# A fused norm, attention and expert layer on eight cores: x is also loaded transposed and centred by a product, every engine's order is written anew, and one subtraction goes to GpSimd

## The chip, the cores and the metric

One Trainium2 chip, all eight of its cores, one launch. Each core computes one of eight independent sequences with the same program and the same weights; the cores do not talk to each other. The time is the device time of the slowest core in microseconds, and the number compared is the median of several executions.

## The reference

Each core has one sequence x of 256 rows and 128 columns, in float32. It is normalised over its columns, and two branches of the normalised rows are added to x.

```python
xn = layernorm(x)                                   # (256, 128)
# attention, 8 heads of 128, chunks of 64 rows
q = rms_norm(xn @ Wq.T) * qk_gain;  k = rms_norm(xn @ Wk.T);  v = xn @ Wv.T
g = sigmoid(xn @ Wg.T + bg)                         # a decay for each head and row
scores = where(tril, q_chunk @ k_chunk.T / sqrt(128), -inf)
y = softmax(scores) @ v_chunk + q_chunk @ state     # state: decayed sum of k.T @ v of the chunks before
# expert choice: 8 experts, each takes its 64 best rows
probs = softmax(xn @ gate_w);  p, m = top_k(probs.T, 64)
ffn[m] += p * (gelu(xn[m] @ w1[e]) @ w2[e])
out = x + (y @ Wo.T) + bfloat16(ffn)
```

## The kernel before

The 256 rows are two tiles (t = 0, 1) of 128 rows, one row to a partition. The eight heads are two groups (g = 0, 1) of four. There is no loop over tiles at run time: the whole program is written out once for each engine, and four lists of names (`pe_steps`, `act_steps`, `dve_steps`, `pool_steps`) hold the order on TensorE, ScalarE, VectorE and GpSimd. Each finished step raises its engine's counter by one, and a step that needs another engine's result waits for that counter to reach the number of the named step. So an engine does its steps strictly in the written order, and whatever stands behind a waiting step waits too. GpSimd besides waits for each of its own steps before the next.

**Start.** SyncE issues all loads in one row: first `xs_in`, which is x by rows, with the small weights beside it (gate weights, bias, gain); then Wq of group 0 in two halves, Wk of group 0, Wq and Wk of group 1, then Wv and Wo for each group. VectorE takes mean and variance of each row (`st`, `mv`), subtracts the mean (`xc0`, `xc1`), TensorE transposes the two centred tiles (`xT0`, `xT1`), and ScalarE and VectorE copy them out of PSUM as `xT` (`cxT0`, `cxT1`). GpSimd makes `rstd` from the variance (`var`, `rstd`). xT is centred but not scaled; `rstd` is brought in later.

**Gates.** `logits` are four small products of xT with the gate weights. VectorE scales them by `rstd` (`lg`); a run of small steps on VectorE and ScalarE leads to `logg` (log of the decay gates) and `probs` (the experts' probabilities). GpSimd splits `logg` in three bfloat16 parts (`lp0`, `ll1`, `lp1`, `ll2`, `lp2`), from which TensorE sums decays with the constant matrices `later` and `whole` (`decayp`). TensorE also transposes `probs` (`pT`); they go to DRAM and come back spread over all partitions for the ranking.

**Projections.** Group 0 is projected in float32: `p00qa`, `p01qa` and `p00q`, `p01q` on the halves of Wq, `p00k`, `p01k` on Wk. Group 1 is projected in three products of split operands (`p10q` to `p11k`): a rounded high part (`wh1q`, `wh1k` on ScalarE, `hxT` for xT) and the rest (`wl1q`, `wl1k`, `lxT`, all three on VectorE). `N0` and `N1` are products of Wv and Wo. Then come the sums of squares (`s..`, on VectorE from squares `q..` of ScalarE, or on ScalarE alone by its accumulator), the inverse roots (`ra`, `rb`, `rn`), the scaled heads (`n..`), their transposes (`T..`) and copies (`c..`), the values (`V..`), the scores (`diag`), the softmax, and the ranking of the experts' rows (`r..`, 16 on VectorE), which ends in the one-hot matrices (`hot1`, `hot0`). From these the chosen rows are gathered (`gather`), go through w1 and w2 (`up`, `dn`), and are scattered back (`sc`). Two output products (`O10`, `O11`) end the program.

On TensorE the order at the start of the projections is `logits`, the six projections of group 0, `decayp`, `pT`, `N0`, and then the four split projections. `bank` in the rows is PSUM, whatever it holds.

Of the kernel before, what the change touches and what calls it, by code (L numbers as in the profile page):

```python
# [12 lines left out]
N_CORES = 8  # L13


def norm_attention_and_expert_choice_ffn_kernel(
    nc: bass.Bass,
    xs: bass.AP,
# [20 lines left out]
    HT = (xs.shape[1] - (H + E + H + 1)) // D  # L39
# [16 lines left out]
    def bc(ap, *shape):  # L56
# [3 lines left out]
    pe_steps = ["xT0", "xT1", "logits", "p00qa", "p01qa", "p00q", "p01q", "p00k", "p01k", "decayp", "pT", "N0",  # L60
# [4 lines left out]
    act_steps = ["cxT0", "hxT0", "hxT1", "gexp", "zexp", "zln", "s00q", "wh1q", "wh1k", "q01q", "q00k", "q01k", "cpT",  # L65
# [4 lines left out]
    dve_steps = ["heat", "st0", "st1", "mv0", "mv1", "xc0", "xc1", "cxT1", "causalb", "lxT1", "lxT0", "lg", "z",  # L70
                 "gmax", "zn", "gsh", "za", "gsum", "ginv", "logg", "slot", "probs", "wl1q", "wl1k", "s01q", "s00k",
# [6 lines left out]
    pool_steps = ["ident0", "ident", "mhalf", "causal0", "causal1", "causal2", "var", "rstd", "ev", "gain", "later0",  # L78
                  "xn1", "later", "whole0", "whole", "identb", "slot_i", "tie0", "lp0", "ll1", "lp1", "ll2", "lp2",
                  "tie1", "tie2", "AZ0", "AZ1", "xn0", "xnh", "xnl", "part0", "part1", "left1", "part2", "left2",  # L80
                  "part3"]
# [3 lines left out]
    with ExitStack() as ctx:  # L85
# [8 lines left out]

        xs_in = sb("xs_in", [P, HT * D + H + E + H + 1])
        x_in = xs_in[:, 0:HT * D].rearrange("p (t d) -> p t d", t=HT)
        small_in = xs_in[:, HT * D:]
# [25 lines left out]
        xc = sb("xc", [P, HT, D])  # L123
# [62 lines left out]
        load_x = sem("load_x")  # L186
# [45 lines left out]
        def _(sp):  # L232
            sp.dma_start(xs_in[:, :], xs).then_inc(load_x, 16)
# [34 lines left out]
        def _(pool):  # L268
# [14 lines left out]

            done("ident0", pool.memset(ident[:, :], 0.0))
            done("ident", pool.affine_select(out=ident[:, :], in_=ident[:, :], compare_op=ALU.not_equal, fill=1.0, base=0,
                                                         pattern=[[-1, P]], channel_multiplier=1))
            done("mhalf", pool.memset(mhalf[:, :], -0.5))
            done("causal0", pool.memset(causal[:, :], 0.0))
            done("causal1", causal_mask(0))
            done("causal2", causal_mask(1))  # L290
            pool.wait_ge(dve_step, dve_at["mv1"])
            done("var", pool.tensor_scalar(var[:, :], mv[:, :, 1], LN_EPS, 0.0, ALU.add, ALU.add))
            done("rstd", pool.tensor_tensor(rstd[:, :], var[:, :], bc(mhalf[:, :], P, HT), ALU.pow))
            done("ev", pool.tensor_scalar(ev[:, :], var[:, :], P * RMS_EPS, 0.0, ALU.mult, ALU.add))
            done("gain", pool.tensor_scalar(gain_c[:, :], gain_in, ROOT, 0.0, ALU.mult, ALU.add))
            done("later0", pool.memset(later[:, :], 0.0))
            pool.wait_ge(dve_step, dve_at["xc1"])
            done("xn1", pool.tensor_scalar(xn[:, 1, :], xc[:, 1, :], rstd[:, 1:2], 0.0, ALU.mult, ALU.add))
            done("later", pool.memset(later[C:P, 0:C], 1.0))
            done("whole0", pool.memset(whole[:, :], 0.0))  # L300
            done("whole", pool.memset(whole[0:C, :], 1.0))
# [715 lines left out]
```

## Time and profile before

| what | us |
|---|---|
| median of 3 executions | 51.44 (51.23 to 51.95) |
| the profiled execution | 51.81 |
| its slowest core (core 6), first to last instruction | 49.85 |
| spans of the other cores | 48.8 to 49.5 |

The profile shows one execution on its slowest core. Its span is 1.96 us shorter than the time that was measured for this execution; that part lies outside the trace. The time is that of the slowest of eight cores, so a step that is late on one core in one execution counts in full. In the rows, a busy time of TensorE counts matmuls that overlap, and a matmul in float32 shows as two passes (two entries for one call).

### The profile page before, as it was taken

The numbers are of one execution on the slowest core, as the hardware profiler recorded it, in microseconds if no ns is written. First come the engines' busy times: TensorE is split into PE (matmuls) and PEld (weight loads), VectorE is DVE, ScalarE is ACT, GpSimd is POOL, SyncE is SP. The second block draws the span as 40 slices with busy tenths as digits, with TensorE's granted clock in tenths as the row PEclk, the third lists the DMA queues.
The fourth block names the chain that finished last, engine by engine and source line by source line (L and its number), as shares of the span: only waits on it lengthen the run. The fifth ranks groups of instructions, "written<-read, shape, count | busy, mean of one in ns | idle before, by whom it ended". The sixth has DMA issues, their size and how long they took to land.

```text
span 49.9 us, 1306 instructions; the slowest of 8 cores (48.8 to 49.9 us)
## 1 busy us (share of the span) xinstructions
PE 42.2 (85%) x484; PEld 34.8 (70%) x484; DVE 34.5 (69%) x109; ACT 31.0 (62%) x108; POOL 10.7 (21%) x40
## 2 busy tenths in 40 slices
PE   0000699999999999999999999999999999999910
PEld 0000398854598769749995399987999999899900
DVE  0008567407999999999999999999939014393820
ACT  3600604099799799989999868600999973532000
POOL 3601877777887100000000000000000000000000
PEclk9999999999999999999999999999999999999999
DMA  0574999762000098998899999999300000000011
GB/s 0 118 109 143 219 337 271 268 256 77 0 2 5 0 279 161 365 253 145 312 385 220 355 325 243 352 325 404 122 0 13 0 0 0 0 0 13 0 52 53
DMA packets 3190, 7.71 MB, mean 155 GB/s; under 512 B 360, under 2 KB 1008, under 8 KB 3184
## 3 DMA queue, kind: packets, MB, share of 16 engines
q1 hardware_dynamic: 3184, 7.62, 52.4%
q8 instruction: 4, 0.07, 0.6%
q14 instruction: 2, 0.02, 0.1%
HBM read 7.48 MB, written 0.14 MB: 153 GB/s over the span
## 4 chain that ended last, share of the span: by engine, by line
PE 84%; DMA 6%; DVE 2%; ACT 1%; issue 0%
PE bank L398 11%; PE bank L432 8%; PE bank L356 7%; PE bank L340 7%; PE bank L361 7%; PE bank L439 7%; DMA xs_in<-xs 6%; PE bank L345 6%; PE bank L336 5%; PE bank L372 4%; PE bank L387 4%; PE bank L350 4%; PE bank L381 2%; PE bank L392 2%; PE bank L458 2%; PE bank L446 2%
## 5 line engine op out<-in xcount | busy, mean ns | idle before, releaser
L765 DVE SCALAR_TENSOR_TENSOR ahead<-probs_row,probs,tie 128x256 bf16<-128x256 f32 x16 | 6.8, 481 | 0.0
L398 PE MATMUL bank<-vS,AT 128*128 128x128 f32 x48 | 6.2, 278 | 0.0
L617 ACT ACTIVATE ex<-bank,neg_max 128x64 f32<-128x64 f32 x16 | 4.4, 371 | 2.5 <-DVE neg_max L770 2.5
L398 PEld LDWEIGHTS bank<-vS,AT 128*128 128x128 f32 x48 | 5.7, 192 | 0.1
L744 DVE TENSOR_TENSOR qk<-bank,rn 128x512 f32<-128x512 f32 x8 | 5.0, 681 | 0.0
L452 PE MATMUL bank<-ident,xc 128*128 128x128 f32 x1 | 0.5, 476 | 4.9 <-DVE xc L805 4.9
L356 PE MATMUL bank<-ident,qk 128*128 128x128 f32 x32 | 4.4, 276 | 0.0
L356 PEld LDWEIGHTS bank<-ident,qk 128*128 128x128 f32 x32 | 3.7, 141 | 0.8 <-DVE qk L744 0.5
L591 ACT ACTIVATE junk<-bank 128x128 bf16<-128x128 f32 x12 | 3.2, 283 | 1.4 <-PE bank L340 1.4
L361 PE MATMUL bank<-wvo,xT 128*128 128x512 f32 x8 | 4.0, 606 | 0.0
L432 PE MATMUL bank<-picked,w_in 128*64 128x64 f32 x128 | 4.0, 223 | 0.0
L432 PEld LDWEIGHTS bank<-picked,w_in 128*64 128x64 f32 x128 | 3.8, 138 | 0.0
L340 PE MATMUL bank<-wqk_in,xT 128*128 128x256 f32 x8 | 3.8, 652 | 0.0
L439 PE MATMUL bank<-w_in,sq 128*64 128x128 f32 x64 | 3.7, 273 | 0.0
L617 ACT ACTIVATION_READ_ACCUMULATOR ex<-bank,neg_max 128x1 f32 x16 | 3.7, 235 | 0.0
L452 PEld LDWEIGHTS bank<-ident,xc 128*128 128x128 f32 x1 | 0.2, 182 | 4.9 <-DVE xc L805 4.9
L439 PEld LDWEIGHTS bank<-w_in,sq 128*64 128x64 f32 x64 | 3.5, 137 | 0.0
L586 ACT ACTIVATE sq<-bank 128x512 f32<-128x512 f32 x5 | 2.9, 600 | 0.7 <-PE bank L336 0.3
L740 DVE TENSOR_REDUCE ssq<-sq 128x4 f32<-128x512 f32 x5 | 3.1, 673 | 0.0
L345 PE MATMUL bank<-wqk_hl,xT_hl 128*128 128x512 f32 x12 | 3.0, 402 | 0.0
L340 PEld LDWEIGHTS bank<-wqk_in,xT 128*128 128x128 f32 x8 | 2.6, 336 | 0.5
L601 ACT ACTIVATE vS<-bank,rstd 128x512 f32<-128x512 f32 x4 | 2.6, 687 | 0.4 <-PE bank L361 0.4
(166 smaller groups left out, 93.0 us busy)
## 6 DMA issues: line engine op xcount, KB each, us to landing
w_in<-w SPq DMA_DIRECT2D x8, 512.0 KB, 12.8
probs_row<-probs_dram SPq DMA_DIRECT2D x2, 512.0 KB, 5.9
wqk_in<-wk_T SPq DMA_DIRECT2D x2, 256.0 KB, 5.8
wv_in<-wv SPq DMA_DIRECT2D x2, 256.0 KB, 7.4
wo_in<-wo_T SPq DMA_DIRECT2D x2, 256.0 KB, 7.5
wqk_in<-wq_T SPq DMA_DIRECT2D x2, 128.0 KB, 4.0
wqk_in<-wq_T SPq DMA_DIRECT2D x1, 256.0 KB, 5.5
xs_in<-xs SPq DMA_DIRECT2D x1, 140.5 KB, 3.2
```

What stands on the lines that cost most here:

```text
L340: return pe.matmul(PJ[0][t]["q"][:, cols], xT[:, t * P:(t + 1) * P], wqk_in[:, 0, cols], start=True, stop=True)
L345: mm = pe.matmul(PJ[g][t][w][:, :], xT_hl[:, a, rows], wqk_hl[:, wi, b, cols], start=(n == 0), stop=(n == 2))
L356: mm = pe.transpose(TB[g][t][w][:, h * P:(h + 1) * P], qk[:, g, t, "qk".index(w), h * P:(h + 1) * P], ident[:, :])
L361: return pe.matmul(V_B[t][g][:, :], xT[:, t * P:(t + 1) * P], wvo[:, g * GW:(g + 1) * GW], start=True, stop=True)
L398: mm = pe.matmul(OB[dst], AT[:, g, h, blk, :], vS[:, src, g * G + h, :], start=(first and h == 0), stop=(last and h == G - 1))
L432: mm = pe.matmul(UPB[i][rows, f * P + j * K:f * P + (j + 1) * K], w1_in[:, e, o:o + C], picked[:, e * K:(e + 1) * K], start=True, stop=Tru ...
L439: mm = pe.matmul(YB[i][j * K:(j + 1) * K, :], hid_T[:, i, f, j * K:(j + 1) * K], w2_in[:, 2 * i + j, f, :], start=(f == 0), stop=(f == FT ...
L591: ins = act.activation(junk[:, g, t, c + h, :], PJ[g][t][w][:, h * P:(h + 1) * P], ACT.Square, accum_out=ssq[:, g, t, c + h:c + h + 1])
L617: ins = act.activation(ex[:, g, n, :], DB[g][:, n * C:(n + 1) * C], ACT.Exp, bias=neg_max[:, g, n:n + 1], accum_out=ssum[g][:, n:n + 1])
L740: return dve.reduce_sum(ssq[:, g, t, cols], sq[:, g, t, cols, :], AX.X)
L744: return dve.tensor_tensor(qk[:, g, t, w, :].rearrange("p (h d) -> p h d", h=G), PJ[g][t][name][:, :].rearrange("p (h d) -> p h d", h=G), ...
L765: return dve.scalar_tensor_tensor(out=ahead[:, t, e, :], in0=probs_row[:, e, :], scalar=probs[:, t, e:e + 1], in1=tie[:, t, :], op0=ALU.su ...
```

## The change

x is loaded twice: once transposed, with the small weights beside it (`xts_in`, 140.5 KB, as large as `xs_in` was), as the first load; and once by rows (`x_in`, 128 KB), as the third load, between the two halves of Wq. The transposed tile is centred by a product with a constant matrix `cent` (1 - 1/128 on the diagonal, -1/128 elsewhere), which GpSimd builds at the start. So `xT0` and `xT1` no longer depend on VectorE; `xc0` and `xc1` are gone. Mean and variance are still taken from x by rows, now from the third load, and `rstd`, `lg` and all that follows hang on them. GpSimd makes `xn` straight from x, the mean and `rstd`.

`wl1k` moves from VectorE to GpSimd. `s00q` becomes a square on ScalarE and a sum on VectorE, like the others. All four orders are laid out anew. In the first part TensorE has `p00qa` ahead of `logits`, `pT` ahead of `decayp`, and `p11q` behind `T00q`; later `diag0` stands ahead of `ends0`, `turn0` and `cross1` ahead of `diag1`, `W1` ahead of `gather`.

```diff
-            sp.dma_start(xs_in[:, :], xs).then_inc(load_x, 16)
+            sp.dma_start(xts_in[:, :], xts).then_inc(load_xt, 16)
...
                 sp.dma_start(wqk_in[:, 0, cols], wq_T[:, cols]).then_inc(load_q0[half], 16)
+                if half == 0:
+                    sp.dma_start(x_in[:, :, :], x).then_inc(load_x, 16)
...
+            def centred(t):
+                return pe.matmul(XT_B[t], cent[:, :], xT_in[:, t * P:(t + 1) * P], start=True, stop=True)
...
-            pe.wait_ge(dve_step, dve_at["xc0"])
-            pe.wait_ge(pool_step, pool_at["ident"])
-            done("xT0", pe.transpose(XT_B[0], xc[:, 0, :], ident[:, :]))
-            pe.wait_ge(dve_step, dve_at["xc1"])
-            done("xT1", pe.transpose(XT_B[1], xc[:, 1, :], ident[:, :]))
+            pe.wait_ge(pool_step, pool_at["cent"])
+            pe.wait_ge(load_xt, 16)
+            done("xT0", centred(0))
+            done("xT1", centred(1))
             pe.wait_ge(act_step, act_at["cxT0"])
+            pe.wait_ge(load_q0[0], 16)
+            done("p00qa", project_half(0, 0))
             pe.wait_ge(dve_step, dve_at["cxT1"])
...
+            pe.wait_ge(dve_step, dve_at["probs"])
+            for t in range(HT):
+                mm = pe.transpose(PT_B[:, t * P:(t + 1) * P], probs[:, t, :], ident[:, :])
+            done("pT", mm)
+            pe.wait_ge(pool_step, pool_at["later"])
...
             pe.wait_ge(act_step, act_at["decaye"])
+            pe.wait_ge(pool_step, pool_at["wl1k"])
             done("p10k", project_split(1, 0, "k"))
...
+            pe.wait_ge(act_step, act_at["cV01"])
             pe.wait_ge(pool_step, pool_at["xnl"])
             done("gather", gather())
```

SyncE's first loads stand so in the program before:

```order
L233 DMA xs_in<-xs 128x281
L246 DMA wqk_in<-wq_T 128x256 x2
L247 DMA wqk_in<-wk_T 128x512
L242 DMA wqk_in<-wq_T 128x512
L242 DMA wqk_in<-wk_T 128x512
L237 DMA wv_in<-wv 128x512
```
and so now:

```order
L234 DMA xts_in<-xts 128x281
L247 DMA wqk_in<-wq_T 128x256
L249 DMA x_in<-x 128x256
L247 DMA wqk_in<-wq_T 128x256
L250 DMA wqk_in<-wk_T 128x512
L243 DMA wqk_in<-wq_T 128x512
L243 DMA wqk_in<-wk_T 128x512
```
x by rows has the place that the second half of Wq had, and every load behind it comes one load of 128 KB later.

VectorE from the arrival of x to the scaled logits `lg`, before (`mv` is mean and variance, `xc` the centred rows):

```order
L798 BN_STATS stats<-xs_in 128x6 [waits load_x]
L799 BN_STATS stats<-xs_in 128x6
L801 BN_AGGR mv<-stats 128x2 [waits dve_step]
L803 BN_AGGR mv<-stats 128x2 [waits dve_step]
L805 TENSOR_SCALAR xc<-xs_in,mv 128x128 [waits dve_step]
L807 TENSOR_SCALAR xc<-xs_in,mv 128x128 [waits dve_step]
L809 COPY xT<-bank 128x128 [waits pe_step]
L811 CAST causal_b<-causal 128x512 [waits pool_step]
L813 TENSOR_TENSOR xT_hl<-xT,xT_hl 128x128 [waits act_step]
L815 TENSOR_TENSOR xT_hl<-xT,xT_hl 128x128
L819 TENSOR_TENSOR lg<-bank,rstd 128x32 [waits pool_step,pe_step]
```
and now, from the copy of xT to `lg`, with the first step behind it:

```order
L807 COPY xT<-bank 128x128 [waits pe_step]
L809 BN_STATS stats<-x_in 128x6 [waits load_x]
L810 BN_STATS stats<-x_in 128x6
L812 BN_AGGR mv<-stats 128x2 [waits dve_step]
L814 BN_AGGR mv<-stats 128x2 [waits dve_step]
L817 TENSOR_TENSOR lg<-bank,rstd 128x32 [waits pe_step,pool_step]
L820 TENSOR_TENSOR xT_hl<-xT,xT_hl 128x128 [waits act_step]
```
The two subtractions are gone, the copy of xT stands ahead of the statistics, and the statistics read `x_in`. A little later on the same engine, from `logg` (written from VectorE's `zl` and `zn`; its row comes first) to the sums of squares, now:

```order
L834 TENSOR_TENSOR logg<-zl,zn 128x16 [waits act_step]
L836 CAST slot<-slot_i 128x64 [waits pool_step]
L837 TENSOR_TENSOR xT_hl<-xT,xT_hl 128x128
L839 TENSOR_REDUCE gsum<-ge 128x2
L841 RECIPROCAL ginv<-gsum 128x2 [waits dve_step]
L747 TENSOR_REDUCE ssq<-sq 128x4 [waits act_step] x2
L847 TENSOR_TENSOR probs<-ge,ginv 128x16 [waits dve_step]
L849 TENSOR_TENSOR wqk_hl<-wqk_in,wqk_hl 128x512 [waits act_step]
L747 TENSOR_REDUCE ssq<-sq 128x4 [waits act_step] x2
```
Two of the sums of squares (`ssq`) stand ahead of `probs`; before, `probs` came two rows behind `logg` and all sums of squares behind the subtractions on Wq and Wk.

GpSimd from the first part of `logg` (`loggp`) on, before (`logl` is what is left of it, `tie` a constant for the ranking, `AT` a tile that is cleared):

```order
L306 CAST loggp<-logg 128x2x8 [waits dve_step,pool_step]
L307 TENSOR_TENSOR logl<-logg,loggp 128x16 [waits pool_step]
L308 CAST loggp<-logl 128x2x8 [waits pool_step]
L309 TENSOR_TENSOR logl<-logl,loggp 128x16 [waits pool_step]
L310 CAST loggp<-logl 128x2x8 [waits pool_step]
L281 AFFINE_SELECT tie<-tie 128x256 [waits pool_step] x2
L313 MEMSET AT 64x4x2x64 [waits pool_step]
```
and now:

```order
L309 CAST loggp<-logg 128x2x8 [waits dve_step,pool_step]
L310 TENSOR_TENSOR logl<-logg,loggp 128x16 [waits pool_step]
L311 MEMSET whole 64x128 [waits pool_step]
L312 TENSOR_SCALAR xn<-x_in,mv,rstd 128x128 [waits pool_step]
L313 CAST loggp<-logl 128x2x8 [waits pool_step]
L314 TENSOR_TENSOR logl<-logl,loggp 128x16 [waits pool_step]
L315 CAST loggp<-logl 128x2x8 [waits pool_step]
L316 MEMSET later 64x64 [waits pool_step]
L317 CAST xn_h<-xn 128x256 [waits pool_step]
L319 TENSOR_TENSOR wqk_hl<-wqk_in,wqk_hl 128x512 [waits act_step,pool_step]
L284 AFFINE_SELECT tie<-tie 128x256 [waits pool_step]
```
Two clearings and half of `xn` stand between the parts of `logg` and the end of `later`, for which TensorE's `decayp` waits; `xn_h` and the subtraction on Wk (`wqk_hl`) follow ahead of `tie`.

## Rows read from the trace of the kernel before

**Rows 1.** The page, busy tenths of TensorE in 40 slices of the span.

```profile
PE   0000699999999999999999999999999999999910
```
**Rows 2.** The chain that ended last, in order of time: start, duration, what.

```profile
0.75 3.18 DMA xs_in<-xs
...
4.65 0.20 DVE xc L805
...
4.89 0.49 PE bank L452
...
5.41 0.29 ACT xT L629
...
6.06 1.00 PE bank L458 x4
7.06 3.60 PE bank L340 x8
...
13.63 0.89 PE bank L350 x8
14.53 2.80 PE bank L345 x12
```
**Rows 3.** Busy time by stage: stretch, length, then each engine, PEclk, DMA share, GB/s.

```profile
6.06:13.63 7.57, 7.57 (x26) 5.22 (x27) 4.66 (x18) 4.24 (x17) 6.01 (x21) 1.00 0.67 204
13.63:33.51 19.88, 19.88 (x204) 16.04 (x203) 19.67 (x66) 16.84 (x62) 2.20 (x8) 1.00 0.80 232
```
**Rows 4.** Timeline, all engines: start, duration, engine, line, operation.

```profile
5.16 0.42 PE L454 MATMUL bank<-ident,xc 128*128 128x128 f32 x1
...
5.21 0.72 POOL L293 TENSOR_TENSOR rstd<-var,mhalf 128x2 f32<-128x2 f32 x1
...
7.10 0.19 DVE L819 TENSOR_TENSOR lg<-bank,rstd 128x32 f32<-128x32 f32 x1 [0.32 <-PE bank L458]
...
8.45 0.17 DVE L837 TENSOR_TENSOR logg<-zl,zn 128x16 f32<-128x16 f32 x1
...
8.76 0.60 DVE L839 CAST slot<-slot_i 128x64 f32<-128x64 int32 x1
8.78 0.52 POOL L304 MEMSET tie<- 128x512 f32 x1
...
9.37 0.20 POOL L306 CAST loggp<-logg 128x16 bf16<-128x16 f32 x1
...
10.49 0.20 POOL L310 CAST loggp<-logl 128x16 bf16<-128x16 f32 x1
...
12.84 1.86 DVE L740 TENSOR_REDUCE ssq<-sq 128x4 f32<-128x512 f32 x3
13.04 0.37 POOL L315 TENSOR_SCALAR xn<-xc,rstd 128x128 f32<-128x128 f32 x1
...
13.95 0.68 POOL L317 TENSOR_TENSOR xn_l<-xn,xn_h 128x256 f16<-128x256 f32 x1
```
**Rows 5.** Second half of Wq: its issue on core 1; issue to landing on cores 3, 6, 1.

```profile
1.65 0.42 SPq L246 DMA_DIRECT2D wqk_in<-wq_T  x1
wqk_in<-wq_T SPq DMA_DIRECT2D x1, 128.0 KB, 2.9
wqk_in<-wq_T SPq DMA_DIRECT2D x1, 128.0 KB, 5.1
wqk_in<-wq_T SPq DMA_DIRECT2D x1, 128.0 KB, 5.6
```
**Rows 6.** First load of Wo, issued at 4.0: issue to landing, cores 6 and 5.

```profile
wo_in<-wo_T SPq DMA_DIRECT2D x1, 256.0 KB, 7.4
wo_in<-wo_T SPq DMA_DIRECT2D x1, 256.0 KB, 8.3
```
**Rows 7.** Projections on Wk of group 0, cores 6 and 4: ns minimum, median, maximum; starts.

```profile
L336 PE MATMUL bank<-wqk_in,xT x4: 593/868/1061, 10.5 to 12.7; 128*128 128x512 f32 x4
L336 PE MATMUL bank<-wqk_in,xT x4: 592/592/592, 9.5 to 10.8; 128*128 128x512 f32 x4
```

More of the change, by code:

```diff
@@ L57, in bc @@
         return ap.broadcast_to(list(shape))
-    pe_steps = ["xT0", "xT1", "logits", "p00qa", "p01qa", "p00q", "p01q", "p00k", "p01k", "decayp", "pT", "N0",
[4 rows of a table removed]
-    act_steps = ["cxT0", "hxT0", "hxT1", "gexp", "zexp", "zln", "s00q", "wh1q", "wh1k", "q01q", "q00k", "q01k", "cpT",
[4 rows of a table removed]
-    dve_steps = ["heat", "st0", "st1", "mv0", "mv1", "xc0", "xc1", "cxT1", "causalb", "lxT1", "lxT0", "lg", "z",
-                 "gmax", "zn", "gsh", "za", "gsum", "ginv", "logg", "slot", "probs", "wl1q", "wl1k", "s01q", "s00k",
[6 rows of a table removed]
[L78 to L81, printed above, removed]
+    pe_steps = ["xT0", "xT1", "p00qa", "logits", "p01qa", "p00q", "p01q", "p00k", "p01k", "pT", "decayp", "N0",
[4 rows of a table added]
+    act_steps = ["cxT0", "hxT1", "hxT0", "gexp", "zexp", "zln", "q00q", "q01q", "wh1q", "wh1k", "q00k", "q01k",
[4 rows of a table added]
+    dve_steps = ["heat", "causalb", "cxT1", "st0", "st1", "mv0", "mv1", "lg", "lxT1", "gmax", "z", "gsh", "zn", "za",
[7 rows of a table added]
+    pool_steps = ["cent0", "later0", "causal0", "cent", "causal2", "AZ0", "mhalf", "causal1", "ident0", "tie0",
+                  "ident", "whole0", "var", "rstd", "xn0", "slot_i", "ev", "gain", "lp0", "ll1", "whole", "xn1",
+                  "lp1", "ll2", "lp2", "later", "xnh", "wl1k", "tie1", "part0", "identb", "part1", "left1", "part2",
+                  "AZ1", "tie2", "left2", "part3", "xnl"]
     pe_at, act_at, dve_at, pool_at = ({name: n + 1 for n, name in enumerate(steps)}
@@ L307, in _ @@
             done("ll1", pool.tensor_tensor(logl[:, 0, :, :], logg[:, :, :], loggp[:, :, 0, :], ALU.subtract))
+            done("whole", pool.memset(whole[0:C, :], 1.0))
+            done("xn1", pool.tensor_scalar(xn[:, 1, :], x_in[:, 1, :], mv[:, 1, 0:1], rstd[:, 1:2], ALU.subtract, ALU.mult))
             done("lp1", pool.tensor_copy(loggp[:, :, 1, :], logl[:, 0, :, :]))
@@ L459, in _ @@
             done("logits", mm)
-            pe.wait_ge(load_q0[0], 16)
-            done("p00qa", project_half(0, 0))
             done("p01qa", project_half(1, 0))
@@ L475, in _ @@
             done("decayp", mm)
-            pe.wait_ge(dve_step, dve_at["probs"])
-            for t in range(HT):
-                mm = pe.transpose(PT_B[:, t * P:(t + 1) * P], probs[:, t, :], ident[:, :])
-            done("pT", mm)
+            pe.wait_ge(load_vo[0][1], 16)
             pe.wait_ge(load_vo[0][0], 16)
-            pe.wait_ge(load_vo[0][1], 16)
             done("N0", value_weights(0))
@@ L640, in _ @@
             act.wait_ge(pe_step, pe_at["p00q"])
-            done("s00q", squares_accum(0, 0, "q"))
+            done("q00q", squares(0, 0, "q"))
+            act.wait_ge(pe_step, pe_at["p01q"])
+            done("q01q", squares(0, 1, "q"))
             act.wait_ge(load_qk[1][0], 16)
@@ L858, in _ @@
                                                    in1=r0[:, 0, 0, :], op0=ALU.mult, op1=ALU.mult))
+            dve.wait_ge(pe_step, pe_at["N0"])
+            done("cN0", dve.tensor_copy(wvo[:, 0 * GW:1 * GW], N_B[0][:, :]))
+            dve.wait_ge(dve_step, dve_at["ra00"])
+            done("rb00", dve.scalar_tensor_tensor(out=rb[:, 0, 0, :], in0=ssq[:, 0, 0, :], scalar=ev[:, 0:1],
+                                                   in1=ra[:, 0, 0, :], op0=ALU.add, op1=ALU.mult))
             dve.wait_ge(act_step, act_at["r001"])
@@ L1006 @@
     shared = {name: np.ascontiguousarray(a) for name, a in shared.items()}
-    maps = [{"xs": np.ascontiguousarray(np.concatenate([x[b].reshape(T // P, P, D).transpose(1, 0, 2).reshape(P, -1), small],
-                                                       axis=1)), **shared} for b in range(N_CORES)]
+    maps = [{"xts": np.ascontiguousarray(np.concatenate([x[b].T, small], axis=1)),
+             "x": np.ascontiguousarray(x[b].reshape(T // P, P, D).transpose(1, 0, 2)), **shared} for b in range(N_CORES)]
     nc = bacc.Bacc("TRN2", target_bir_lowering=False, num_devices=1)
```

271 lines of the change are left out of this document (128 added, 143 removed), and 29 rows, old and new, of tables (act_steps, dve_steps, pe_steps).

## The prediction, made before the changed kernel ran

> **What bounds the kernel now.** I read the busy strip of the page first. TensorE does nothing for the first tenth of the span and is then at nine tenths or more in nearly every slice up to the last [rows 1]. The table by stage sharpens this: from 6.06 to 33.51 us, where the gather begins, TensorE has no gap at all, and VectorE has 0.2 us of idle time in the 19.88 us from 13.63 on [rows 3]. So two engines are full there. The chain that ended last says what stands ahead of that: the load of x, which lands at 0.75 + 3.18 = 3.93, then VectorE up to the centred rows (4.85), the transpose, ScalarE's copy, and from 6.06 an unbroken row of products [rows 2]. Two lessons: time can be won ahead of 6.06, where TensorE waits; and whatever makes TensorE wait behind 6.06 is added to the end, since there is no gap that could take it up.
>
> I fix one point on TensorE for the whole argument: the start of `N0`, at 13.63 [rows 2]. From there to the end of the span it is 49.85 - 13.63 = 36.22 us, and with the 1.96 us outside the trace the time is N0 + 38.2. Everything below asks when `N0` can start.
>
> **The head of TensorE.** The product with `cent` waits for the first load alone; the constant is built by GpSimd's first four steps, some 0.3 us each [rows 4], before 2 us. It starts at 3.95 instead of 4.89 [rows 2]. It is dearer than the transpose, as a float32 product is two passes where the transpose is one: the first transpose took 0.49 and the second ended 0.20 later, at 5.16 + 0.42 = 5.58 [rows 2, 4]. So the first product ends at 3.95 + 0.49 + 0.21 = 4.65, the second 0.42 later, at 5.07. ScalarE's copy of 0.29 [rows 2] and two hops end at 4.98, and there `p00qa` starts. It lasts 0.9 (3.60 for four [rows 2]) and covers the wait of `logits` for VectorE's copy of the second tile, which ends at 5.4. Before, the row of products began at 6.06; the work in it is the same. So TensorE alone would be 1.08 us earlier, with `N0` at 12.55. That is the gain that the change can have, and it holds only if nothing that `N0` stands behind is later than 12.55.
>
> **x by rows.** Mean and variance now wait for the third load. The trace has a load in just that place, of the same 128 KB: the second half of Wq, issued at 1.65. From issue to landing it took 2.9 us on core 3, 5.1 on core 6 and 5.6 on core 1, the other cores lying between [rows 5]. So x by rows lands at 4.55, 6.75 and 7.25 there, against 3.93 on core 6 before. Call this X. The chain from it, from rows of before:
> - statistics to `rstd`: x landed at 3.93 and `rstd` ended at 5.21 + 0.72 = 5.93 [rows 2, 4], 2.00; `lg` starts at X + 2.05.
> - `lg` to the end of `logg`: 7.10 to 8.62 [rows 4], 1.52, and 0.20 for `lxT1`, which now stands between (a step of that size is 0.20 in the chain [rows 2]): X + 3.77.
> - `lp0` to `lp2`: 9.37 to 10.69, 1.32; a small step of GpSimd comes every 0.28 (four steps from 9.37 to 10.49 [rows 4]). Now `whole`, `xn1` and `later` stand in this row: 0.28 + 0.45 + 0.28, `xn1` by 0.37 and the hop behind it [rows 4]. With a hop of 0.1 ahead: X + 6.2.
> - `decayp` and its hop, 0.2: **N0 = X + 6.4.**
>
> `probs`, for which `pT` waits, comes a little sooner: behind `logg` stand four small steps (0.7), two sums of 0.62 (1.86 for three [rows 4]) and itself, X + 5.9. Before, all this was hidden: `lp2` was done at 10.69, and TensorE, with `decayp` and `pT` between, came to `N0` at 13.63. That cover is gone. By this chain `N0` starts at 10.95 on core 3 (where TensorE then sets it), 13.15 on core 6 and 13.65 on core 1. So on a core with a late x the new wait eats half of the head's gain, or all of it: 13.65 is where core 6 stood before.
>
> **The weights.** 128 KB more lie ahead of every load from the second half of Wq on. The stage behind 6.06 moved 204 GB/s on average [rows 3], so they cost 0.6 us. Wo of group 0, for which `N0` waits too, was issued at 4.0 and landed 7.4 later on core 6 and 8.3 on core 5 [rows 6]: 11.4 and 12.3, now 12.0 and 12.9. So core 5 has `N0` no earlier than 12.9.
>
> **wl1k on GpSimd.** It takes a step of 512 columns from VectorE, and `s00q` as a sum (0.62 [rows 4]) gives one back. From `wl1q` on VectorE has some 1.3 us less to do, since one subtraction and one sum no longer stand there. That full stretch starts at X + 5.9, 12.65 for core 6; before, the sums began at 12.84 [rows 4] behind two subtractions of about their size, so it started at some 11.5: later by 1.1, shorter by 1.3. So it stays level with TensorE at the one-hots and isn't the new bound; I count up to 0.2 for the first scaled head, which now comes after `cN0`. On GpSimd the nearest rows are the subtraction for `xn_l`, 256 columns in 0.68, and a small step of 0.20 [rows 4]: 0.002 us a column, so 1.2 for 512. It starts behind `xn_h` at X + 6.7 and ends at X + 7.9; `p10k` behind `N0` (0.89) and `p10q` (a quarter of 2.80 [rows 2]) wants it at X + 8.0. So 1.2 is hidden with nothing to spare. The bounds: 0.6, if GpSimd did as well as VectorE, and 2.4, if float32 in all three operands costs double the float16 of the row.
>
> One rule speaks against this move. In the trace VectorE's little `slot` cast took 0.60 and ended 0.06 after GpSimd's clearing of `tie` (8.78 to 9.30) [rows 4]: it stood still while GpSimd wrote. The Trainium skill, SBUF — State Buffer, "SBUF: two separate sides", says that the two engines share a pair of ports which one instruction holds to its end, and that VectorE operations with two inputs in SBUF are held up too while GpSimd reads SBUF. By that rule `wl1k` would hold up `ra00` until it ends, some 0.2 us more for the first transposes; by the row alone, nothing. My sum leaves it out.
>
> **The rest of the order.** Behind `N0` the same products follow; the swaps (`diag0` ahead of `ends0`, `cross1` ahead of `diag1`, `W1` ahead of `gather`) move waits of ScalarE and VectorE, not work. `W1` and `gather` both wait for `hot0`, the new wait for `cV01` has the 2 us of `O00` and `O01` as cover, and behind `gather` the tail is as before. I cost it at nothing, and at 0.2 either way for the range.
>
> **Sum.** On core 1's landing the time is 13.65 + 38.2 = 51.85, on core 6's 51.35, on core 5's by the weights 51.1, and where all is early 12.55 + 38.2 = 50.75. The slowest of eight cores counts, and two of eight had a landing over 6.7, so most executions will have one such core. I take core 6's value and half of the small extras: **51.5**. The profiled execution of before was itself 0.37 above the median, since its slowest core had the latest first load; with the new bound on the third load this lateness no longer counts, so I scale nothing.
>
> **Rivals.**
> (1) *The head's gain in full.* If x by rows lands by 6.1 on all eight cores, TensorE sets `N0`, at 12.55 or a little less: 50.4 to 50.9. For it: five of eight landings in this trace were under 5.5. Against: it must hold on the slowest core, and the weights of core 5 too.
> (2) *Slower: `wl1k` is late.* If it takes 2.4 instead of 1.2 on GpSimd, `p10k` waits 1.1 us in the full stretch, and the time is 52.6; it decides from 1.3 on. GpSimd holds the ports then too. Against it is the linear scale of the two rows.
> (3) *The clock does not move along.* The same product took up to 1061 ns and then 593 on core 6, while on core 4 all four took 592 [rows 7]: the first products run at the lower of the two levels (1.2 and 2.4 GHz), although the granted clock reads 1.00 in both stages [rows 3], and the rise came at another time on another core. If it stays where it was on core 6, half of the 1.08 is lost: N0 at 13.09, 51.3. It changes nothing where x is later.
>
> **How the numbers follow.** Forecast (x by rows or the weights set `N0`, 51.0 to 51.9): 0.6. Rival 1: 0.2, rival 2: 0.12, rival 3: 0.08. A difference under 2% (1.03 us) can hardly be told from no change here, so faster is below 50.41 and slower above 52.47. Faster: a bit over half of rival 1, 0.13. Slower: most of rival 2 and a landing behind 7.8 us, 0.12. Within: 0.75. The range 50.6 to 52.3 leaves out the low end of rival 1 and the top of rival 2.
>
> **What would show it.** After the change, TensorE's first product at about 3 to 4 us and `p00qa` some 1.0 behind it; then a gap on TensorE ahead of `pT` or `decayp`, whose releaser is VectorE or GpSimd, in cores where x by rows lands behind 6 us; `N0` at X + 6.4; no gap ahead of `p10k`. The forecast is wrong if the third load lands early on every core, or if a wait shows up behind `N0` that the old order did not have.

## The result and the profile after

| what | before | after |
|---|---|---|
| median, us | 51.33 (51.11 to 51.95, 4 runs) | 52.31 (52.19 to 54.07, 4 runs) |
| profiled execution, us | 51.81 | 52.42 |
| span of its slowest core (core 6), us | 49.85 | 50.30 |

The ratio of after to before is 1.017, with a 95% interval of 1.011 to 1.024: slower, by a little less than the 2% below which I had called it no change. All ratios here leave out executions over 1.5% above the fastest of their kernel and those in which one half of the chip was over 1% longer at a lower clock, while the medians count all; for two experiments too few were left for a ratio, and there I compare the cores of the profiled execution.

The chain that ended last, on core 6 after the change (start, duration, what), shows where the time went. It answers to [rows 2].

```profile
1.64 4.84 DMA x_in<-x
...
7.70 0.73 POOL rstd L303
...
9.80 0.22 ACT zl L648
10.36 0.23 POOL loggp L309
10.67 0.22 POOL logl L310
10.94 0.21 POOL whole L311
11.25 0.81 POOL xn L312
12.12 0.62 POOL loggp L313
12.81 0.23 POOL logl L314
13.09 0.21 POOL loggp L315
13.55 0.23 PE bank L485 x3
14.20 1.13 DVE ra L856
15.34 0.60 DVE wvo L859
16.28 0.25 DVE rb L870
16.53 0.61 DVE qk L751
17.18 0.66 PE bank L367 x4
```
Before, the chain ran through TensorE from 6.06 on. Now it is x by rows, landing at 1.64 + 4.84 = 6.48, then the statistics, the gates, and GpSimd's row, and TensorE joins for good only at 17.18, with the first transpose of a scaled head (`T00q`). What TensorE waited for until then stands in its waits (engine, tile, line, releaser: total, times, longest):

```profile
PE bank L347 <- POOL mhalf L294: 3.2, 1, 3.2
PE bank L485 <- POOL later L316: 1.0, 1, 1.0
PE bank L481 <- DVE probs L847: 0.5, 1, 0.5
```
The first is the wait for the first load, which the view puts down to a GpSimd step that ended shortly before. The other two are new: 1.5 us in which TensorE had the projections behind it and stood ahead of `pT` and `decayp`.

The timeline of core 6 has the prices of the steps in question (start, duration, engine, line):

```profile
3.20 1.19 PE L347 MATMUL bank<-xts_in,cent 128*128 128x128 f32 x4 [3.20 <-POOL mhalf L294]
4.33 1.22 PE L351 MATMUL bank<-wqk_in,xT 128*128 128x256 f32 x2
...
8.53 0.92 POOL L304 TENSOR_SCALAR xn<-x_in,mv,rstd 128x128 f32<-128x128 f32 x1
...
11.98 0.68 DVE L849 TENSOR_TENSOR wqk_hl<-wqk_in,wqk_hl 128x512 fp32r<-128x512 f32 x1
...
13.35 0.15 POOL L316 MEMSET later<- 64x64 bf16 x1
...
13.71 1.14 PE L361 MATMUL bank<-wo_in,wv_in 128*128 128x128 f32 x8
...
14.04 1.27 POOL L319 TENSOR_TENSOR wqk_hl<-wqk_in,wqk_hl 128x512 fp32r<-128x512 f32 x1
...
16.45 1.28 DVE L751 TENSOR_TENSOR qk<-bank,rn 128x512 f32<-128x512 f32 x2
```

Most telling are the eight cores side by side: spans, and what x by rows took from issue (at 1.64) to landing on the longest and the shortest.

```profile
core 0: 49.2 us, clock 1.000
...
core 6: 50.3 us, clock 1.000
```
```profile
x_in<-x SPq DMA_DIRECT2D x1, 128.0 KB, 4.8
x_in<-x SPq DMA_DIRECT2D x1, 128.0 KB, 3.8
```
The first of these is core 6, the second core 0: 1.09 us apart in landing (6.48 and 5.39), 1.06 apart in span. Taken over all eight cores, x by rows lands at 5.39 to 6.48, and the span less that landing is 43.82 to 43.94. So the end hangs on this one load, with a fixed chain behind it. (On core 7 the chain that ended last starts with the second half of Wq instead, which landed at 7.65; its distance to x agrees by chance.) Before, the span less the landing of the *first* load was 45.8 to 46.2 on all cores, with landings of 2.91 to 3.93.

### The profile page after: what moved, and what is told of

It is laid out like the page before. It is cut to its first block, busy times and chain, and to the rows that moved or that the text cites. A ratio compares the mean times of both kernels' runs of the same rounds, so it can differ in the third digit from the quotient of the medians.

```text
span 50.3 us, 1307 instructions; the slowest of 8 cores (49.2 to 50.3 us)
## 1 busy us (share of the span) xinstructions
PE 43.1 (86%) x486; PEld 34.8 (69%) x486; DVE 34.0 (68%) x107; ACT 30.2 (60%) x101; POOL 13.8 (28%) x43
## 4 chain that ended last, share of the span: by engine, by line
PE 62%; DVE 11%; DMA 10%; POOL 7%; issue 2%; SPq 2%; ACT 1%; POOLq 0%
PE bank L409 11%; DMA x_in<-x 10%; PE bank L443 8%; PE bank L367 8%; PE bank L372 7%; PE bank L450 7%; PE bank L383 4%; PE bank L398 4%; DVE ra L856 2%; PE bank L392 2%; PE bank L457 2%; PE bank L361 2%; PE bank L403 2%; PE bank L415 2%; POOL xn L312 2%
## 5 line engine op out<-in xcount | busy, mean ns | idle before, releaser
L351 PE MATMUL bank<-wqk_in,xT 128*128 128x256 f32 x8 | 4.5, 692 | 0.0
L347 PE MATMUL bank<-xts_in,cent 128*128 128x128 f32 x4 | 1.2, 454 | 3.2 <-POOL mhalf L294 3.2
L747 DVE TENSOR_REDUCE ssq<-sq 128x4 f32<-128x512 f32 x6 | 3.9, 672 | 0.0
L347 PEld LDWEIGHTS bank<-xts_in,cent 128*128 128x128 f32 x4 | 0.9, 322 | 3.2 <-POOL mhalf L294 3.2
L398 PEld LDWEIGHTS bank<-qT,kT 128*128 128x128 f32 x16 | 2.0, 191 | 1.1 <-DVE sinv L927 0.6
## 6 DMA issues: line engine op xcount, KB each, us to landing
xts_in<-xts SPq DMA_DIRECT2D x1, 140.5 KB, 2.3
```

What stands on the lines that cost most here:

```text
L351: return pe.matmul(PJ[0][t]["q"][:, cols], xT[:, t * P:(t + 1) * P], wqk_in[:, 0, cols], start=True, stop=True)
L398: mm = pe.matmul(XB[g][:, h * P:(h + 1) * P], kT[:, g, h, 0:P], qT[:, g, h, P:T], start=True, stop=True)
L747: return dve.reduce_sum(ssq[:, g, t, cols], sq[:, g, t, cols, :], AX.X)
```

## The experiments

Theory: x by rows, being the third load, sets the end, and GpSimd's row makes the chain behind it longer. Rivals: the new orders cost the time; `wl1k` on GpSimd does; the added traffic does. In the table, "landing" is that of the load on which the span hangs by the theory, in the profiled execution. Each ratio is to executions of the kernel before that ran beside that kernel (their medians are 51.33 to 51.74), so it is not the quotient of two medians of the table.

| kernel | median, us | ratio, 95% | landing, us | span less landing |
|---|---|---|---|---|
| after | 52.31 | 1.017 [1.011, 1.024] | x, 5.4 to 6.5 | 43.8 to 43.9 |
| x alone | 53.25 | 1.022 [1.013, 1.030] | x, 5.3 to 7.4 | 44.3 to 44.6 |
| orders alone | 51.08 | 0.991 [0.987, 0.995] | first load, 2.8 to 3.2 | 45.4 to 45.7, core 0: 46.5 |
| one load more | 51.78 | 1.007 [1.003, 1.012] | first load, 2.8 to 3.5 | 45.9 to 46.3 |
| x second | 52.72 | 1.026 [1.020, 1.032] | first half of Wq, 4.8 to 6.6 | 43.9 to 44.2 |
| x from ScalarE | 52.53 | 1.017 [1.004, 1.029] | see below | |
| GpSimd's row freed | 52.09 | 1.008 [1.003, 1.012] | x, 5.4 to 6.5 | 43.5 to 43.6 on six cores |
| wl1k back | 52.73 | too few | x, 5.6 to 6.2 | 43.8 to 44.1 |
| row freed, wl1k back | 53.04 | too few | x, 5.1 to 6.0 | 43.3 to 43.6 on six cores |
| orders alone, wl1k back | 51.78 | 1.000 [0.996, 1.004] | first load, 2.9 to 4.2 | 45.3 to 46.4 |
| variance by a product | 54.32 | 1.053 [1.047, 1.058] | | |
| the same, mean on ScalarE | 53.07 | 1.024 [1.017, 1.032] | | |
| orders alone, TensorE heated | 52.03 | 0.993 [0.987, 0.999] | | |

**The two halves.** *x alone*: the old orders, with only what the second load needs.

```diff
-            sp.dma_start(xs_in[:, :], xs).then_inc(load_x, 16)
+            sp.dma_start(xts_in[:, :], xts).then_inc(load_xt, 16)
...
+                if half == 0:
+                    sp.dma_start(x_in[:, :, :], x).then_inc(load_x, 16)
```


> The old orders with the change of x alone: x transposed first, x by rows third, centred by a product, no step moved but the copy of xT, which stands ahead of the statistics; wl1k stays on VectorE. Theory (the late landing of x by rows sets the end, whatever the order): x lands at 5.4 to 6.5 us, in the old GpSimd row the parts of logg end some 7.2 us behind it, N0 starts about 7.6 behind it, and the time is 52.0 to 52.6, as slow as the whole change. Rival (the new orders and wl1k on GpSimd cost the time): TensorE's earlier head is kept and the time is 50.3 to 51.0.

*Orders alone*: the new orders and `wl1k` on GpSimd, with x loaded and centred as before.

```diff
-            sp.dma_start(xts_in[:, :], xts).then_inc(load_xt, 16)
+            sp.dma_start(xs_in[:, :], xs).then_inc(load_x, 16)
...
+            done("xT0", pe.transpose(XT_B[0], xc[:, 0, :], ident[:, :]))
```


> The new orders, with wl1k on GpSimd and s00q as a sum, but x as before: one load by rows, first, centred on VectorE and transposed. Theory (landing of x): nothing waits for a late load, TensorE starts its projections at 5.8 to 6.1 us as before, and the time is 51.0 to 51.6, like before. Rival (orders and wl1k): 52.0 or more.

The second load alone makes the kernel 2.2% slower, and its median lies above the 52.0 to 52.6 expected; the orders alone make it 0.9% faster. The rival that the orders cost the time falls. The slowest core of the orders alone, core 0, hangs not on its first load but on its second: the first half of Wq landed at 5.91, and the span is 43.6 more.

**The traffic.** Before, with one load more in the third place, which nothing reads.

```diff
+                if half == 0:
+                    sp.dma_start(more_in[:, :], xs[:, 0:HT * D]).then_inc(load_more, 16)
```


> The kernel before with one load of 128 KB more in the third place, into a tile that nothing reads. It prices the traffic of the second copy of x alone: no step waits for it but the end of the program. Theory (the copy costs where it is waited for, not as traffic): 0 to 0.4 us, 51.4 to 52.0, ratio 1.000 to 1.008, the added time being that of the second half of Wq that lands later. Rival (traffic delays the weights, and these the end): 0.8 us or more, ratio over 1.015.

It costs 0.7%, 0.3 to 0.4 us: the traffic has a price, but a third of what x alone costs. The rest comes with the wait for it. Where the 0.7% arise the profiled execution does not show: behind the first load its spans are those of before.

**Which load stands third.** x by rows ahead of Wq:

```diff
+            sp.dma_start(x_in[:, :, :], x).then_inc(load_x, 16)
             for half in range(2):
...
-                if half == 0:
-                    sp.dma_start(x_in[:, :, :], x).then_inc(load_x, 16)
```


> The whole change with x by rows loaded second instead of third, ahead of both halves of Wq. Theory (the end is 43.9 us behind the landing of x by rows): x lands at 3.7 to 4.8 instead of 5.4 to 6.5, its chain would end at 48.7 at the latest, TensorE instead waits for the first half of Wq, which lands at 5.4 to 6.5, and then sets the end: 50.8 to 51.6. Rival (orders and wl1k): the time stays within 0.3 of 52.2.

The expectation failed, in a useful way. x by rows now lands at 3.3 to 4.9, but TensorE waits for the first half of Wq, which is third. On core 4:

```profile
PE bank L350 <- DMA wqk_in<-wq_T: 2.2, 1, 2.2
```
The span less the landing of that half of Wq is again 43.9 to 44.2 on all cores. Next, x by rows issued by ScalarE at its start:

```diff
-                if half == 0:
-                    sp.dma_start(x_in[:, :, :], x).then_inc(load_x, 16)
...
+            act.dma_start(x_in[:, :, :], x).then_inc(load_x, 16)
```


> The whole change, but x by rows is issued by ScalarE at its start instead of as the third load of SyncE, so it no longer waits for its turn in that row. Theory (the landing of x by rows sets the end): from that landing to the end of the span it stays 43.9 us, as long as TensorE does not become the bound first. If x by rows lands by 4.5 on every core, the time is 50.2 to 51.0. If the transfers share the same engines and it lands as before at 5.4 to 6.5, the time is that of the whole change, 52.0 to 52.5. In both cases the span of each core is its landing plus 43.9. Rival (the new orders or wl1k cost the time): 52.0 to 52.5 also where x lands early.

x by rows now lands at 3.6 to 4.4 on every core, and yet the time is that of the whole change. My first case is refuted (a landing by 4.5 did not give 50.2 to 51.0), and the law of 43.9 us from x does not hold where x is early. The chain of core 2, the slowest, and the loads of Wq's halves on cores 2 and 5 (KB each, median us to landing) show what took its place:

```profile
1.17 5.28 DMA wqk_in<-wq_T
6.45 0.14 issue
6.58 1.19 PE bank L349 x2
```
```profile
wqk_in<-wq_T SPq DMA_DIRECT2D x2, 128.0 KB, 5.2
wqk_in<-wq_T SPq DMA_DIRECT2D x2, 128.0 KB, 3.2
```
On core 2 the first half of Wq landed at 6.45, its span is 50.5, 44.0 more; on core 5 it landed at 4.17, and the span is 48.8. Three loads are wanted early now, and on the worst core the one that came last set the time. Nor does the head's gain show where all three come early: on core 5 (3.42, 4.17 and 3.76) the span is that of the fastest core before, 48.8. There VectorE's statistics stand behind its copy of xT, which waits for TensorE's products, and `rstd` ends at 6.90, 3.1 behind x instead of 2.0.

**GpSimd's row.** `xn1` and the two clearings moved out of the row, and `decayp` waiting for `lp2`:

```diff
-            done("xn1", pool.tensor_scalar(xn[:, 1, :], x_in[:, 1, :], mv[:, 1, 0:1], rstd[:, 1:2], ALU.subtract, ALU.mult))
...
+            done("xn1", pool.tensor_scalar(xn[:, 1, :], x_in[:, 1, :], mv[:, 1, 0:1], rstd[:, 1:2], ALU.subtract, ALU.mult))
...
-            pe.wait_ge(pool_step, pool_at["later"])
+            pe.wait_ge(pool_step, pool_at["lp2"])
```


> The whole change, but on GpSimd the clearings whole and later stand ahead of var and xn1 stands behind lp2, so the parts of logg follow each other; decayp waits for lp2. Theory (the chain from x through GpSimd to decayp sets N0): the row from lp0 to the last part shrinks from 3.1 to 1.3 us, N0 is then set by probs and pT at 6.4 behind the landing instead of 7.4, and the time falls by 0.8 to 1.1, to 51.1 to 51.5. Rival (wl1k on GpSimd, which holds VectorE's first ra for 1 us, sets the end): wl1k is still there, and the time stays within 0.3 of 52.2.

By the span less the landing it gives 0.3 us of the hoped-for 1.0, and the time, 52.09, is that of the rival. TensorE has a new wait, for `wl1k` (waits of TensorE, then the timeline of core 6):

```profile
PE bank L356 <- POOL wqk_hl L319: 0.8, 1, 0.8
```
```profile
11.29 1.36 POOL L316 TENSOR_SCALAR xn<-x_in,mv,rstd 128x128 f32<-128x128 f32 x1
...
13.19 1.27 POOL L319 TENSOR_TENSOR wqk_hl<-wqk_in,wqk_hl 128x512 fp32r<-128x512 f32 x1
13.34 1.15 DVE L856 SCALAR_TENSOR_TENSOR ra<-r 128x8 f32<-128x8 f32 x1
```
`ra00` works on 8 columns and took 1.15, ending as `wl1k` did. That is where the 0.3 come from: `wl1k` ends 8.5 behind the landing of x instead of 8.8, `ra00` with it, and the span is shorter by as much. On core 7 `wl1k` was nearly over when `ra00` came, which took 0.23, and the span is landing + 43.0. (On core 5 it is 44.0, as TensorE waited 0.8 us for the second half of Wq.) Then `wl1k` alone back on VectorE:

```diff
-            done("wl1k", pool.tensor_tensor(wqk_hl[:, 1, 1, 1 * GW:2 * GW], wqk_in[:, 1, 1 * GW:2 * GW],
+            done("wl1k", dve.tensor_tensor(wqk_hl[:, 1, 1, 1 * GW:2 * GW], wqk_in[:, 1, 1 * GW:2 * GW],
```


> The whole change with wl1k back on VectorE, behind wl1q; nothing else is moved. Theory (the landing of x by rows and GpSimd's row ahead of decayp set the start of N0): that start stays at the landing of x by rows + 7.4; behind it ra00 no longer stands still for 1.0 us but VectorE has 0.6 us more of subtraction ahead of its sums, so the time moves by less than 0.3 us: 52.0 to 52.4. Rival (wl1k on GpSimd is what costs): 51.3 to 51.8, the span 0.5 to 1.0 us shorter for the same landing.

The span less the landing is unchanged, as the theory had it: GpSimd's hold of `ra00` costs as much here as the subtraction does on VectorE. (The median, 52.73, is above the 52.0 to 52.4 expected; the executions reach from 51.67 to 53.36.) Both edits together:

```diff
-            pe.wait_ge(pool_step, pool_at["later"])
+            pe.wait_ge(pool_step, pool_at["lp2"])
...
-            pe.wait_ge(pool_step, pool_at["wl1k"])
+            pe.wait_ge(dve_step, dve_at["wl1k"])
```


> The whole change with both of GpSimd's costs taken away: xn1 and the two clearings do not stand between the parts of logg, decayp waits for lp2, and wl1k is back on VectorE. Theory: freeing the row alone gave 0.35 us of the 1.0 it should give, because wl1k on GpSimd then held ra00 and TensorE waited for it; with that gone too, the first transpose of the split projections comes at 16.4 instead of 16.95 and the span is the landing of x by rows + 43.0 to 43.3, the time 51.4 to 51.8. Rival (VectorE's full stretch behind probs is the bound whatever GpSimd does): landing + 43.5 or more, 51.9 to 52.2.

On six cores the span is landing + 43.3 to 43.6, some 0.5 less than after, at or just above the expected 43.0 to 43.3; two of the six lie nearer the rival's 43.5 or more. On the two others weights were late: 44.0 on core 3, and 46.0 on core 5, where Wk of group 0 landed at 10.7 and TensorE waited 1.4 us for it. The times missed: of four executions one, 51.62, lies in the 51.4 to 51.8 expected, and the others took 53.0 or more. So two costs on GpSimd are real, but half a microsecond in all.

**wl1k where x is early.** The orders alone, with `wl1k` back on VectorE (the same edit as above):

```diff
-            pe.wait_ge(pool_step, pool_at["wl1k"])
+            pe.wait_ge(dve_step, dve_at["wl1k"])
```


> The orders alone (x by rows first, as before the change), with wl1k back on VectorE. It prices wl1k on GpSimd where no wait for x covers it. In the run of the orders alone wl1k ended ahead of p10k and ra00 stood still for nothing, so the theory has the spans within 0.2 us for the same landing of the first load: landing + 45.3 to 45.7, time 50.8 to 51.4. Rival (the move to GpSimd is what the new orders gain by): 0.5 us more, 51.5 to 51.9.

Here the rival was right: the whole gain of the orders alone, 0.9%, is gone. VectorE on core 7 of the orders alone, from the sums to the scaled heads, and on core 6 with `wl1k` back:

```profile
11.82 1.28 DVE L738 TENSOR_REDUCE ssq<-sq 128x4 f32<-128x512 f32 x2
13.11 0.20 DVE L851 SCALAR_TENSOR_TENSOR ra<-r 128x8 f32<-128x8 f32 x1
...
14.42 1.28 DVE L742 TENSOR_TENSOR qk<-bank,rn 128x512 f32<-128x512 f32 x2
```
```profile
11.59 0.89 DVE L844 TENSOR_TENSOR wqk_hl<-wqk_in,wqk_hl 128x512 fp32r<-128x512 f32 x1
12.39 1.26 DVE L735 TENSOR_REDUCE ssq<-sq 128x4 f32<-128x512 f32 x2
13.67 0.17 DVE L851 SCALAR_TENSOR_TENSOR ra<-r 128x8 f32<-128x8 f32 x1
...
14.83 1.28 DVE L739 TENSOR_TENSOR qk<-bank,rn 128x512 f32<-128x512 f32 x2
```
With x early, `wl1k` on GpSimd is over just as `ra00` comes, and VectorE is 0.4 us ahead at the scaled heads. By the ratio of 1.000, known to 0.4%, nothing else in the new orders gains.

**The change without its third load.** The variance from the transposed tile itself: ScalarE squares it and TensorE sums it by a product, and x by rows goes behind the first Wv and Wo.

```diff
+                mm = pe.matmul(VAR_B[:, t:t + 1], sx[:, t * P:(t + 1) * P], invd[:, :], start=True, stop=True)
+            done("varp", mm)
...
+                mm = pe.matmul(MEAN_B[:, t:t + 1], xT_in[:, t * P:(t + 1) * P], invd[:, :], start=True, stop=True)
+            done("means", mm)
```


> The change without its late load: the variance comes from the centred transposed tile itself (ScalarE squares it, TensorE sums the squares by a product with a column of 1/128), the mean by such a product shortly before pT, so that x by rows is wanted only for xn and the residual; it is loaded behind the first Wv and Wo. GpSimd's row is freed and wl1k is on VectorE as in the run that takes away both of GpSimd's costs. Theory (only the wait for a third load made the change slower): two loads are then wanted early, as before the change, and the head's gain shows: p00qa at 4.3 on most cores, rstd at 7.0, logg at 8.5, N0 at 11.1 to 12.0, set by TensorE or by Wo, which landed between 9.3 and 12.3 in the run of the orders alone. The time is 50.1 to 50.9, ratio 0.975 to 0.99. Rival (the product with cent, the new orders or the squares cost more than the head gives back): 51.2 or more.

This missed the top of its range by 3.4 us. One cause is a wait that I had made myself (waits of VectorE, core 7): the copy of the mean, written ahead of `wl1q`, waits for a product that TensorE does only behind all projections.

```profile
DVE mean L853 <- PE bank L483: 2.3, 1, 2.3
```
So the mean went to ScalarE, and `wl1k` to GpSimd:

```diff
-            done("mean", dve.tensor_copy(mean[:, :], MEAN_B))
...
+                done(f"xsum{t}", act.activation(junk[:, 0, 0, t, :], x_in[:, t, :], ACT.Copy, scale=1.0 / D,
+                                                accum_out=mean[:, t:t + 1]))
```


> The run with the variance by a product, without what I hold for its faults: the mean comes from ScalarE (a copy of x by rows with a running sum, twice, behind cV10), so neither TensorE makes it nor VectorE waits for it ahead of wl1q; wl1k is on GpSimd behind lp2. Theory (the earlier variant lost 2.3 us of VectorE to the wait for the mean and 0.35 to 0.5 us of TensorE to its product): the wait for the scaled heads and that for decay_e ahead of the split projections are gone, the first transpose comes 3.1 to 3.5 us behind N0, and N0 at 11.9 to 12.6, later where the clock rises late; time 50.9 to 51.6, ratio 0.985 to 1.0. Rival (the change's early start is worth nothing, since TensorE works at the lower clock level until the same time, and the small products are simply added): 51.8 to 52.6.

2.9% of the ratio came back, but it is still slower than before, beyond even the rival's range. The early start is there on core 6, `p00qa` at 4.16 instead of 5.0, and yet `N0` starts at 11.57 there, against 11.62, 11.87 and 12.10 on the three fastest cores of the orders alone: the products for the variance (5.17 to 5.89) and somewhat slower `logits` use the 0.84 us up, and `p01qa` starts at 6.74, against 6.72 on core 7 of the orders alone. On all eight cores 0.5 us more lie behind the first scaled head `n00q` (34.4 from its start to the end, 33.9 in the orders alone). The slowest core has a loss of its own. Passes over 512 columns on cores 6 and 7 (ns minimum, median, maximum; first and last start):

```profile
L345 PE MATMUL bank<-wqk_in,xT x4: 592/592/637, 9.4 to 10.8; 128*128 128x512 f32 x4
L345 PE MATMUL bank<-wqk_in,xT x4: 677/1061/1061, 10.8 to 13.3; 128*128 128x512 f32 x4
```
Core 7 had the first half of Wq at 5.39 and TensorE's clock at the lower level almost to the end of the projections. Its span is 50.9, that of core 6 48.8. What of the 0.5 is due to ScalarE's sums and what to `xn`, which now falls into the ranking, I have not separated.

**The clock.** The orders alone, with products of zeros on TensorE from 0.98 us on:

```diff
+            pe.wait_ge(dve_step, dve_at["heat"])
+            warm(26)
             pe.wait_ge(dve_step, dve_at["xc0"])
```


> The orders alone, with 26 bfloat16 products of a tile of zeros on TensorE between 0.95 us and the first transpose at 4.15, into a bank that is free then. It asks whether the head is bound by the clock level. In all runs so far the float32 projections of group 0 ran at the lower level (1061 for a pass over 512 columns) until some time between 8.3 and 13 us, whether they began at 4.3 or at 6.0, and at 592 behind it. If work from 0.95 on brings the rise forward by some 3 us, N0 comes at 10.5 to 11.3 where Wo is there, and the end 0.5 to 1.2 us sooner: 50.0 to 50.7, ratio 0.97 to 0.985. If products of zeros do not move the rise, 50.8 to 51.4, ratio 0.988 to 0.998, or 0.2 more where they delay the first transpose.

On cores 4 and 6 the rise came ahead of the first projection. On core 1 it did too, but TensorE then waited until 6.38 for the first half of Wq, and after two passes and `logits` it was at the lower level again (granted clock 0.55 from 7 to 9 us). On the other five cores the first pass wholly at the higher level starts at 8.9 to 13.1 us, against 10.0 to 12.1 in the orders alone. Passes over 256 columns on cores 4 and 5:

```profile
L341 PE MATMUL bank<-wqk_in,xT x8: 379/379/462, 5.3 to 7.3; 128*128 128x256 f32 x8
L341 PE MATMUL bank<-wqk_in,xT x8: 634/634/793, 5.0 to 9.0; 128*128 128x256 f32 x8
```
Core 4 then has `pT` at 9.97, but waits 1.4 us for `probs` and `later`, `wl1k` holds its `ra00` for 1.13 us, and its span is 47.9, only 0.5 less than that of core 5. The slowest core, which had no early rise and the first half of Wq at 6.0, sets the time. The ratio is that of the orders alone; the median of all twelve executions, 52.03, is even above that of before beside it, 51.57.

The best version is therefore the orders alone: 0.991 [0.987, 0.995] of before, faster than both kernels, if by less than 2%.

## Why the prediction was right, and where it was wrong

The forecast had the right load and the right kind of core, but it counted from the wrong point, `N0`, which I had read on core 6 of the kernel before alone. On its core 4 `N0` stands 1.9 us earlier (start, duration, engine, line):

```profile
11.57 1.05 PE L350 MATMUL bank<-wo_in,wv_in 128*128 128x128 f32 x8
15.30 1.28 DVE L744 TENSOR_TENSOR qk<-bank,rn 128x512 f32<-128x512 f32 x2
16.04 1.25 PE L356 MATMUL bank<-ident,qk 128*128 128x128 f32 x8 [0.35 <-DVE qk L744]
```
and on core 6:

```profile
13.47 1.05 PE L350 MATMUL bank<-wo_in,wv_in 128*128 128x128 f32 x8
17.16 1.04 PE L356 MATMUL bank<-ident,qk 128*128 128x128 f32 x8
```
Behind the first load that is 8.3 against 9.5, yet the span behind that load is 45.8 against 45.9: TensorE, early on core 4, waits there for VectorE's first scaled head `n00q` (the row of `qk`). From `N0` to the end it is 36.3 to 37.5 on the eight cores by the timeline; core 6, with 36.4, is near the least, and a head of TensorE 1.08 us sooner could not bring 1.08. What does keep its distance from the end is `n00q`: 33.8 to 34.1 us from its start, on 99 of the 112 cores in the fourteen traces, whatever the kernel (34.3 to 34.4 on the others, eight of them with the mean on ScalarE). From before to after it moved on core 6 from 15.92 to 16.45, by 0.53, and the span grew by 0.45. So the step that VectorE "stays level with TensorE" and "isn't the new bound" failed.

- **What sets the end.** That the wait for x by rows would take the head's gain back, and that the slowest of eight cores would show it, was right; the chip shows it in the constant span behind the landing. The landing of core 6 was forecast at 6.75 and was 6.48.
- **The head of TensorE.** The first product waits for the load alone, as said. `p00qa` starts 1.27 behind the landing of the first load (3.06) instead of 1.05, since the first product starts 0.14 behind that landing and ScalarE's copy waits for it until 4.00. Against the old row of products, 2.13 behind its landing [rows 2], the gain was 0.86, not 1.08; nothing hung on it.
- **The chain to `logg`.** `rstd` ended at X + 1.95 (2.00 forecast), and `logg` at X + 3.75 (3.77).
- **A second failing step: GpSimd's row from `lp0`.** I had `later` done at X + 6.2. The row took from 10.36 to 13.50, 3.14 us instead of 2.33. Two of its terms are too small: `xn1`, which I priced by the old scaling at 0.37 [rows 4], took 0.80 (the new instruction takes two values per partition where the old one took one); and `lp1` took 0.61 instead of 0.20. It ends as `wl1q` does on VectorE (11.98 + 0.68). With the hops this makes `N0` X + 7.4 by the chain (13.87), where I had said X + 6.4. In my sum this shift of 1.0 us separates 52.42 from the 51.35 that I had worked out for core 6's landing, less 0.27 for the earlier landing, with 0.2 behind `N0` and 0.16 outside the trace. But the row reaches the end only in small part by `N0`: with the row freed `N0` comes 1.2 us sooner behind x on core 6 (6.0 instead of 7.2 in the timeline) and the end only 0.3. What reaches the end comes by `wl1k`, which stands behind it on GpSimd, and by `ra00`, which `wl1k` holds.
- **From `N0` to the end**: 36.43 instead of 36.22. That it agrees with the 0.2 that I had allowed for the first scaled head is luck, as this distance is no constant. `T00q` started at 17.18, 3.31 behind `N0`; `N0` itself (0.89) and the nine passes of the split projections that now stand ahead of it (nine twelfths of 2.80 [rows 2]) take 2.99, so some 0.3 us were lost to the late scaled heads.
- **The rule on the ports.** GpSimd's `wl1k` ran from 14.04 to 15.31, and `ra00`, with two inputs in SBUF, from 14.20 to 15.33. The Trainium skill, SBUF — State Buffer, "SBUF: two separate sides", has such a VectorE operation fully blocked until GpSimd's ends; the trace agrees, and it agrees the other way round for `lp1` under `wl1q`. I had given the rule 0.2 us and left it out of the sum. `ra00` lost 1.0 us. With the row freed, the core without the hold ends 0.5 sooner behind x than those with it, so the rule's price was too low and belonged in the sum.
- **`wl1k` on GpSimd**: 1.27 us (1.2 forecast), and TensorE did not wait for it. So rival 2 (2.4 us) did not come; freeing the row brings such a wait of 0.8 us.
- **The weights**: 0.6 us by my sum; 0.3 to 0.4 us by the run with one load more.
- **The rest of the order** at nothing: right by the run of the orders with `wl1k` back, 1.000 [0.996, 1.004]. That taking `wl1k` off VectorE gains 0.9% where x is early I had not counted on.
- **Rival 3, the clock**: it did not set the time. The rise came at another time on each core here too; whether an earlier start of the projections moves it the runs do not show.
- **Rival 1** was given five of eight third loads under 5.5 us in the trace of before; it was six. After the change it was three, and two landed behind the 6.1 that it needed.

The time lies at the very upper edge of my range, 0.8 above my value, and the sign is that of the smaller chance, slower, if by less than 2%. That it did not lie further off owes something to luck: x landed 0.27 earlier than I had taken it.

## What to carry to other kernels

Before a step is put behind another load, count how many loads the first steps then need, and take the latest landing of the last of them on any core, not the typical one: here, moving loads about within the row only chose which one is late. Before a point is fixed from which the end is counted, look at it on every core: a point that keeps its distance from the end on one core alone does not set the end. Price a moved instruction by its own operands, not by its neighbour's, when it stands in a row that another engine waits for. Work given to GpSimd was free here only where no two-input step of VectorE fell into its time.

## What the runs showed of the hardware

- A third load of 128 KB, issued at 1.64, landed between 4.1 and 7.8 us over all runs, whatever tile it was, and in the orders alone between 4.1 and 6.9 on cores that do the same. x issued from a second queue landed at 3.6 to 4.4; the second load of the first queue then landed at 6.45 on core 2, though without a second queue it was as late as 6.25 (TensorE heated, core 1).
- A `tensor_scalar` on GpSimd over 128 columns took 0.80 us with two values per partition (mean and `rstd`) and 0.37 with one (`rstd`); under VectorE's `wl1q` the first took 1.36.
- The rise of TensorE's clock from the lower to the higher of its levels (1061 and 592 ns for a pass over 512 columns) came at another time on each core of one execution: where TensorE was not heated, the first projection wholly at the higher level started at 8.1 us at the earliest, and on the latest core (core 5 with the row freed and `wl1k` back) the last projection, from 13.45, still took 1061. 26 products of zeros from 0.98 us on brought the rise ahead of 5.3 on two cores to stay, and on a third until about 7 us. The Trainium skill, TensorE: Matmul & The Clock Gate, "Part 1: The HAM clock gate", says that the same kernel has a different number of slow products from run to run. The traces show it from core to core; none shows two runs of one kernel.
